# Four PSUM banks for the exponentials' scores and three for the maximum scores, in place of three and four

## The diff under test

The exponentials' scores rotate over banks 0 to 3, the value sums move from bank 3 to bank 4, and the ring of maximum scores, which the final projections also use, has banks 5 to 7. The starting credits and the wait of the final projections follow. No instruction is added or removed.

```diff
-        OUT_BANK = 3
-        EXP_CREDIT, PV_CREDIT, MX_CREDIT = 3, 2, 4
+        OUT_BANK = 4
+        EXP_CREDIT, PV_CREDIT, MX_CREDIT = 4, 2, 3
...
-                    sc.activation(pt[:, s % 4, j, lo:CH], bank(n % 3)[:, lo:CH], ACT.Exp).then_inc(s_exp, 1)
+                    sc.activation(pt[:, s % 4, j, lo:CH], bank(n % 4)[:, lo:CH], ACT.Exp).then_inc(s_exp, 1)
...
-                src = bank(4 + n % 4, nj * w).rearrange("p (j w) -> p j w", j=nj)
+                src = bank(5 + n % 3, nj * w).rearrange("p (j w) -> p j w", j=nj)
...
-                out = bank(4 + ((g - 1) * NP + p) % 4)
+                out = bank(5 + ((g - 1) * NP + p) % 3)
...
-                    out = bank(n % 3)
+                    out = bank(n % 4)
...
-                if m >= 4:
-                    pe.wait_ge(s_inv, m - 3)
+                if m >= 3:
+                    pe.wait_ge(s_inv, m - 2)
```

More of the change, by code:

```diff
@@ L1000, in negate @@
                 dve.wait_ge(ready, n + 1)
-                src = bank(6 if first else 4 + n % 4, P, HG * QT)
+                src = bank(6 if first else 5 + n % 3, P, HG * QT)
                 v.tensor_scalar(nr[:, par, 0, :], src, -1.0, None, ALU.mult).then_inc(s_nstep, 1)
@@ L1118, in _ @@
                     o, both = (ot[:, g, n * 2 * P:(n + 1) * 2 * P] for g in (NG - 1, NG - 2))
-                    total = bank(4 + m % 4, 2 * P)
+                    total = bank(5 + m % 3, 2 * P)
                     v.reciprocal(total, total).then_inc(s_lastr, 1)
@@ L1128, in _ @@
                     dve.wait_ge(s_fin, m + 1)
-                    v.tensor_tensor(x_sb[:, n, :], x_sb[:, n, :], bank(4 + m % 4, D), ALU.add).then_inc(s_inv, 1)
+                    v.tensor_tensor(x_sb[:, n, :], x_sb[:, n, :], bank(5 + m % 3, D), ALU.add).then_inc(s_inv, 1)
         @block.tensor
@@ L1359, in final @@
                     pe.wait_ge(s_mxf, MX_CREDIT + (NG - 1) * NP)
-                if m >= 4:
-                    pe.wait_ge(s_inv, m - 3)
+                if m >= 3:
+                    pe.wait_ge(s_inv, m - 2)
                 if kind == "last":
                     pe.wait_ge(s_ev, (NG - 1) * 2 + 2 + n // 2)
-                    ins = te.matmul(bank(4 + m % 4, 2 * P), last_sel[:, 0:P], ot[:, NG - 1, n * 2 * P:(n + 1) * 2 * P],
+                    ins = te.matmul(bank(5 + m % 3, 2 * P), last_sel[:, 0:P], ot[:, NG - 1, n * 2 * P:(n + 1) * 2 * P],
                                     start=True, stop=True)
@@ L1371, in final @@
                     for c in range(KC):
-                        ins = te.matmul(bank(4 + m % 4, D), ot[:, n // QT * 4 + 2 * c, n % QT * P:(n % QT + 1) * P],
+                        ins = te.matmul(bank(5 + m % 3, D), ot[:, n // QT * 4 + 2 * c, n % QT * P:(n % QT + 1) * P],
                                         wo_t[:, c, :], start=c == 0, stop=c == KC - 1)
```

## The computation

```python
xn = layernorm(x)
q, k, v = split(xn @ qkv_w.T + qkv_b)                 # 16 heads of 16
scores = q @ k.T * scale + alibi_slope * (kpos - qpos) # causal
attn = softmax(scores) @ v
attn = attn @ out_w.T + out_b
combine = top2(sigmoid(xn @ gate_w) + expert_bias)     # normalised scores
ffn = silu(xn @ sg) * (xn @ su) @ sd + sum_e combine_e * expert_e(xn)
y = x + attn + ffn
```

## Baseline

| | before |
|---|---|
| measured time, median of 3 | 454.89 us |
| the profiled execution, its own time | 451.19 us |
| its span in the trace | 449.0 us |
| TensorE (PE) busy | 409.8 us, 91% |
| VectorE (DVE) busy | 330.8 us, 74% |
| ScalarE (ACT) busy | 240.4 us, 54% |
| 320 to 350 us: PE, DVE, ACT busy | 30.00, 25.86, 23.10 us |
| 410 to 430 us: PE, DVE, ACT busy | 18.41, 10.02, 12.47 us |

### One profiled run, no edit

How to read it: one execution, slowest core, us unless ns; L and a number is a source line. 1 busy time by engine, 2 the same in 40 slices (tenths; PEclk the granted TensorE clock), 3 DMA queues, 4 the chain that set the end, 5 groups by cost and what they waited for, 6 DMA issues and landing times.

```text
span 449.0 us, 8271 instructions
## 1 busy us (share of the span) xinstructions
PE 409.8 (91%) x2796; PEld 246.0 (55%) x2796; DVE 330.8 (74%) x888; ACT 240.4 (54%) x565; POOL 181.6 (40%) x200
## 2 busy tenths in 40 slices
PE   3589899837999999989999999999999999999995
PEld 3438788725777777754454354553545435435444
DVE  3777899461576767688888888888888988854346
ACT  1641365102434343334868677687776777776740
POOL 2292377796000000004888888887400104900000
PEclk9898999987999999998999999999999999999999
DMA  8888999999999964414129266191540410002312
GB/s 266 201 348 312 343 370 325 298 259 159 225 240 251 247 182 137 130 69 152 36 61 174 60 129 118 52 174 24 96 74 3 91 14 5 0 13 44 95 37 82
DMA packets 50202, 66.15 MB, mean 147 GB/s; under 512 B 12401, under 2 KB 42997, under 8 KB 48595
## 3 DMA queue, kind: packets, MB, share of 16 engines
q1 hardware_dynamic: 45379, 54.92, 46.0%
q0 software_dynamic: 3680, 10.31, 9.1%
q10 hardware_dynamic: 1104, 0.41, 0.4%
HBM read 39.17 MB, written 27.12 MB: 148 GB/s over the span
## 4 chain that ended last, share of the span: by engine, by line
PE 69%; DVE 12%; POOL 7%; DMA 5%; issue 3%; ACT 2%; SPq 0%; POOLq 0%; DVEq 0%
PE ps L1350 14%; PE ps L1334 13%; PE ps L1320 11%; PE ps L1244 9%; POOL sorted_tokens L590 7%; PE ps L1260 5%; DVE masked L1065 3%; PE ps L1337 3%; DMA x_in<-sorted_tokens 3%; PE ps L1372 2%; PE ps L1139 2%; PE ps L1235 2%; DVE mx_lo L1068 2%; PE ps L1273 2%; DMA x_sb<-x 2%
## 5 line engine op out<-in xcount | busy, mean ns | idle before, releaser
L783 ACT ACTIVATE pt<-ps 128x512 f32<-128x512 f32 (+3 forms) x384 | 159.1, 505 | 63.4 <-PE ps L1337 49.1
L1065 DVE CUSTOM_DVE_ANT_0 masked<-ps,above_row 128x384 bf16<-128x384 f32 (+3 forms) x168 | 85.5, 526 | 8.1 <-PE ps L1320 8.1
L1068 DVE TENSOR_REDUCE mx_lo<-ps 128x1 f32<-128x512 f32 x112 | 77.0, 687 | 13.9 <-PE ps L1320 13.9
L624 POOL DMA_INDIRECT yg<-sorted_outputs,slot_i x32 | 32.3, 1010 | 106.4 <-DMA sorted_outputs<-y_out 98.1
L1350 PE MATMUL ps<-pt,vg 128*32 128x512 f32 (+3 forms) x768 | 71.9, 492 | 0.0
L1334 PE MATMUL ps<-qk 111*128 111x512 bf16 (+3 forms) x192 | 58.3, 329 | 2.7 <-ACT pt L783 1.6
L1334 PE MATMUL ps<-qs,ks 111*128 111x512 bf16 (+3 forms) x192 | 59.9, 328 | 0.0
L1320 PE MATMUL ps<-qk 108*128 108x512 bf16 (+3 forms) x192 | 58.4, 327 | 0.2
L1337 PE MATMUL ps<-cbf 128*128 128x128 bf16 x256 | 53.8, 220 | 0.0
L1244 PE MATMUL ps<-w_gu,hx 128*128 x188 | 51.9, 401 | 1.8 <-issue 1.6
L1320 PE MATMUL ps<-ks,qs 108*128 108x512 bf16 (+3 forms) x144 | 44.7, 339 | 1.0 <-DVE y_out L1023 0.5
(11 more groups left out here) (183 smaller groups left out, 703.4 us busy)
## 6 DMA issues: line engine op xcount, KB each, us to landing
sorted_tokens<-y_out SPq DMA_DIRECT2D x12, 512.0 KB, 4.9
qk_parts<-parts SPq DMA_DIRECT2D x16, 384.0 KB, 4.6
x_in<-sorted_tokens SPq DMA_DIRECT2D x47, 128.0 KB, 4.7
sorted_outputs<-y_out SPq DMA_DIRECT2D x47, 128.0 KB, 3.8
qk<-qk_parts SPq DMA_DIRECT2D x8, 384.0 KB
w_gu<-e_gu SPq DMA_DIRECT2D x1, 2816.0 KB, 13.5
x_sb<-x SPq DMA_DIRECT2D x4, 512.0 KB, 8.4
w_dn<-e_dn SPq DMA_DIRECT2D x1, 2048.0 KB, 7.8
```

The lines of the kernel that those rows point to most:

```text
L624: g_.indirect_dma_start(out=yg[:, n % 4, :], out_offset=None, in_=ysd, in_offset=bass.IndirectOffsetOnAxis(ap=slot_i[:, k, t:t + 1], axis= ...
L783: sc.activation(pt[:, s % 4, j, lo:CH], bank(n % 3)[:, lo:CH], ACT.Exp).then_inc(s_exp, 1)
L1065: v.tensor_tensor_reduce(masked[:, n % 4, 0:w], src[:, 0, :], above_row[:, CH - w:], 1.0, NEG, ALU.add, ALU.max, dst).then_inc(s_mxf, 1)
L1068: v.reduce_max(dst, src, axis=AX.X).then_inc(s_mxf, 1)
```

## Measured

The edit cost 1.3% of the run time.

The changed kernel takes 460.72 us, median of 4 runs (457.36 to 462.80), against 455.20 us for the kernel before, whose own range over 4 runs beside it is 452.93 to 457.27. The ratio is 1.0129, with an interval of 1.0079 to 1.0179: slower by 5.9 us of 454.89, or 5.5 us as the medians stand. The profiled execution has a span of 455.2 us, against 449.0.

The account below looks back on a forecast made before the run. TensorE's single issue order feeds both readers, and VectorE has less slack than ScalarE. Ring cost 8.5 us, less 3.5 us over seven groups and 2 us at the end, is 3 us slower: 458.0 us, range 451.5 to 465.0.

Parts of the forecast that it names:

- a slowdown as the likeliest case: Whole kernel: chance 0.53 slower, 0.27 within 0.5%, 0.20 faster by over 0.5%.
- VectorE has the least slack: Attention stage, stretch from 320 us: VectorE busy 25.9 of 30 us, ScalarE 23.1, so VectorE has less slack.
- The ring's price: Maximum scores before bursts: three banks start bursts about 0.2 us later; 1.2 us per group, 8.5 us over seven.
- The first giveback: Groups with maxima: fourth exponential bank cuts TensorE's waits for ScalarE, saving 0.5 us per group, 3.5 us over seven.
- The last group: Last group, without maximum scores: ScalarE stands in the chain; a fourth bank holds 0.5 us more work across a burst, saving 2 us.
- The way to the other side: Attention stage: TensorE sets the pace, VectorE's slack absorbs the shorter ring, only ScalarE holds go: 450 us; faster given 0.20.

Follow-up runs that it names:

- the base: Kernel before (four maximum banks, three exponential banks) with VectorE reading only half of each maximum piece of the upper four query tiles; 453.65 us, ratio 0.9990.

## Afterwards

### Why the prediction was right on the whole, and where it was wrong

Forecast were 458.0 us, range 451.5 to 465.0, and a slowdown as the likeliest case; measured were 460.72 us, at a ratio of 1.0129 (1.0079 to 1.0179).

**The main cause.** With three PSUM banks in place of four for the maximum scores, TensorE, which issues in one fixed order, is held before them by VectorE. With the number of maximum scores in flight cut from four to three, nothing else, the kernel took 464.04 us, ratio 1.0189, and its six groups with maxima 177.47 us of the span, where the kernel before has 169.47 and the changed one 177.28. In the changed kernel the delays of matmuls for maximum scores, counted over the undisturbed distance to the matmul ahead, come to about 11.6 us over those groups, against about 3.3 us. VectorE and TensorE then take turns. When a burst of value products of 1.9 us begins (one was followed in detail), VectorE has only two pieces of 0.69 and 0.55 us left, one fewer than with four banks, and runs dry (28.9 us ahead of its reductions over the whole kernel, against 22.0). After it TensorE, with only three banks to run ahead into, goes at VectorE's pace.

**VectorE has the least slack: right.** The forecast said that VectorE, busy for 25.9 of 30 us, has less slack than ScalarE and that its bank is the dearer one. That held, and was tested: with VectorE's reading of the wide pieces halved, the kernel with three banks for maxima and four for exponentials took 448.16 us and the one with four and three 453.65 us; the order of the two is reversed. The same halving with four banks for maxima and three for exponentials gained nothing measurable over the kernel before (ratio 0.9990, 0.9944 to 1.0035). So VectorE's pace is hidden by a ring of four and not by a ring of three. The halving also frees each bank sooner; that share was not measured by itself.

**The ring's price: right.** It was put at 1.2 us per group and 8.5 us in all, from bursts that would begin about 0.2 us later. Measured are 1.3 us for each of six groups, and 9.0 us from the first maximum score to the last in the changed kernel; with the credit alone cut it is 9.1 us there, and 8.6 us by the ratio (0.0189 of 454.89). The detail was too narrow: not only the last maximum piece ahead of a burst is held, but nearly half of all pieces, 138 waits against 31 in seven groups of 43. The interval between two bursts grows by about 0.3 us in three of the four that were compared.

**The first giveback: wrong.** The step was that a fourth bank for exponentials saves about 0.5 us per group, 3.5 us over seven, since weight loads waited 17.6 us for ScalarE. It saves nothing there: with three tiles of exponentials' scores in flight in the changed kernel the six groups took 176.76 us, with four 177.28 us. Of the 17.6 us only about half (9.2 us in 36 times) lay in the groups with maxima, and these waits fell to 0.5 us in 3 times with the ring of three while still only three tiles of exponentials' scores were in flight. The ring's holds had already given ScalarE its time, and the fourth bank had nothing left to take away. The forecast added two terms of one in-order queue that overlap: the shorter wait can't be subtracted while the longer one grows. Only with VectorE relieved did the change gain 0.43 us per group, or about 0.2 without a wait for a DMA that the base had, where 0.5 was forecast.

**The last group: right in kind, half in size.** Forecast were 2 us, as that group has no maxima and ScalarE stands in its chain. Measured are 3.9 us, with the fourth bank in flight (59.26 us from the copy of the seventh group's first half to the end) and without it (63.13 us). The forecast's own 0.5 us a burst is about what was found, but eight intervals between bursts lie behind the last maximum score, and each became 0.3 to 0.7 us shorter. In the chain of the kernel before ScalarE's exponentials (0.3 to 0.6 us a time) return seven times between 398 and 414 us, with 3.2 us together, and again behind that.

By these terms 9.0 for the ring less 3.9 behind it leaves 5.1 us, where 5.9 were measured; the difference is inside the interval (3.6 to 8.1 us). So the forecast came as near as 3 us partly by luck: it gave back 3.5 us in the groups that never came and 1.9 us too few behind them, and the two errors partly cancel.

**The way to the other side** that was named, TensorE setting the pace while VectorE's slack absorbs the shorter ring, giving 450 us, is what happens when VectorE really has slack: 448.16 us with its reading halved.

The Trainium skill, Perfetto Trace Analysis, section "Optimization Strategy", says that the same gap repeating on the engine that should be saturated can mean too little PSUM for the next tile. This trace agrees, with a limit: the gap that repeats, ahead of TensorE's weight loads, is ended by VectorE in 138 places, and quicker reductions removed most of it (14 waits, 4.4 us) with the banks left as they were. The Trainium skill, Perfetto Trace Analysis, section "Matmul Optimizations", asks that all eight banks be used; both kernels do, and they differ by 1.3% in how the banks are shared out.

What stays open is how much the length of the bursts has to do with it. With bursts of half the length the ring of three cost 2.8 us over six groups in place of 7.8, but TensorE's own work grew by about 11 us there, which also gives VectorE slack. A shorter burst without more TensorE work wasn't tried.

### What to carry to other kernels

Where one engine feeds two readers from a fixed order, give the spare bank to the reader with the least slack, not to the one with the largest sum of waits in the profile: here a bank taken from VectorE (86% busy in the stretch) cost 9 us, and the 9.2 us of waits for ScalarE beside the maxima were worth nothing. Sum waits by stage: the other 9 us of them, behind the last maximum, were worth 3.9 us. Cutting a credit by one, with the banks left in place, prices a buffer in one line. And a share of banks that is right for most of a kernel can be wrong for a stage without the second reader, as the 3.9 us behind the last maximum show.

### What the runs showed that I had not expected

Splitting a burst of value products costs TensorE time: with 36 more and shorter bursts over six groups, its own time grew by about 11 us (worked out from the distances between matmul starts), some 0.3 us each, and the whole kernel went from 454.39 to 461.91 us. And taking about a fifth off VectorE's busy time in the groups (101.45 us of 150 from 240 us on, against 128.88) changed the time by nothing measurable with the ring of four, though VectorE stands in the chain that ended last with 12% of the span.
